# One shift DMA per head group, and the masked attention's value products two key tiles at a time

## The edit

The four DMAs of a group's shift become one. For that the cut maxima are laid out as (part, head, tile) and no longer as (tile, part, head), and one semaphore counts the shifts of all groups. In the masked stage alone, the products of two key tiles are issued one behind the other, at the units with u = 1 and u = 9 of a group, and no longer one key tile at u = 1, 5, 9 and 13; the other two stages keep their order.

```diff
-        self.shift = [sig(f"shift{s}", 16 * T) for s in range(NG)]
+        self.shift = sig("shift", 16)
...
         sp.wait_ge(a.m_sb.sem, a.m_sb.at(G, 1))
-        for t in range(T):
-            sp.dma_start(mem.qst[g][ROWS:KROWS, :, t * P:(t + 1) * P],
-                         mem.mT[t * PARTS * HG:(t + 1) * PARTS * HG, :]).then_inc(a.shift[g].sem, 16)
+        sp.dma_start(mem.qst[g][ROWS:KROWS, :, :].rearrange("a h (t n) -> a (h t) n", t=T), mem.mT[:, :])\
+          .then_inc(a.shift.sem, 16)
...
-    def maxima(G, used=None):
+    def maxima(G):
         act.wait_ge(a.m_ps.sem, a.m_ps.at(G, 1))
-        if used is not None:
-            b, g = used
-            act.wait_ge(a.shift[g].sem, a.shift[g].at(b, 16 * T))
+        if G:
+            act.wait_ge(a.shift.sem, a.shift.at(G))
...
         if u == 0:
-            pe.wait_ge(a.shift[g].sem, a.shift[g].at(b, 16 * T))
+            pe.wait_ge(a.shift.sem, a.shift.at(G + 1))
...
-    def products(G, g, kt):
-        pe.wait_ge(a.p_exp.sem, a.p_exp.at(G, HG * (kt + 1)))
-        if kt == 0:
+    together = 2 if a.masked else 1
+
+    def products(G, g, first):
+        pe.wait_ge(a.p_exp.sem, a.p_exp.at(G, HG * (first + together)))
+        if first == 0:
             pe.wait_ge(a.vg_ready.sem, a.vg_ready.at(G, 1))
             pe.wait_ge(a.ot_sb.sem, a.ot_sb.at(G))
-        for h in range(HG):
-            ins = pe.matmul(ps[h * VW:(h + 1) * VW, OB, :], mem.vg[g % 2][:, kt, h, :], mem.probs[:, kt, h, :],
-                            start=(kt == 0), stop=(kt == T - 1))
-        ins.then_inc(a.pv.sem, 1)
+        for kt in range(first, first + together):
+            for h in range(HG):
+                ins = pe.matmul(ps[h * VW:(h + 1) * VW, OB, :], mem.vg[g % 2][:, kt, h, :], mem.probs[:, kt, h, :],
+                                start=(kt == 0), stop=(kt == T - 1))
+            ins.then_inc(a.pv.sem, 1)
...
-                at = u - HG - LATE + 1
-                if at < 0 and u == LATE - 1 and not (first and g == 0):
-                    products(G - 1, (g - 1) % NG, T - 1)
-                if at >= 0 and at % HG == 0:
-                    products(G, g, at // HG)
+                at = u + 1 - LATE
+                if at == 0 and not (first and g == 0):
+                    products(G - 1, (g - 1) % NG, T - together)
+                if at > 0 and at % (together * HG) == 0:
+                    products(G, g, at // HG - together)
...
     G = B * NG - 1
-    products(G, NG - 1, T - 1)
+    products(G, NG - 1, T - together)
...
-        mparts = mem.mparts[:, 0:T * PARTS * HG].rearrange("p (t a h) -> p t a h", t=T, a=PARTS)
-        hi, mid, lo = (mparts[:, :, i, :] for i in range(PARTS))
+        mparts = mem.mparts[:, 0:T * PARTS * HG].rearrange("p (a h t) -> p a t h", a=PARTS, h=HG)
+        hi, mid, lo = (mparts[:, i, :, :] for i in range(PARTS))
```

More of the change, by code:

```diff
@@ L924, in body @@
                 if u == M_STEP and not (last and g == NG - 1):
-                    maxima(G + 1, (b, g))
+                    maxima(G + 1)
                 if last and (g, u) == HALF_TURN:
```

## The computation

```python
def _L0_xattn_ref(Q, K, V, mask, W_Q, W_K, W_V, W_O):
    B, S, D, H = (4, 512, 256, 16)
    DK = D // H
    ...
    q = _split_heads(Q @ W_Q.T)
    k = _split_heads(K @ W_K.T)
    v = _split_heads(V @ W_V.T)
    scores = jnp.einsum('bhqd,bhkd->bhqk', q, k) / jnp.sqrt(jnp.float32(DK))
    scores = jnp.where(mask == 0, -jnp.inf, scores)
    weights = jax.nn.softmax(scores, axis=-1)
    weights = jnp.nan_to_num(weights, nan=0.0)
    attn = jnp.einsum('bhqk,bhkd->bhqd', weights, v)
    ...
    return attn @ W_O.T
...
x = x + _L0_xattn_ref(_layernorm(x, axis=-1), ctx_1024, ctx_1024, mask_Bx1xSxS2_ik0, ...)
x = x + _L0_ffn_ref(_layernorm(x, axis=-1), ...)
x = x + _L1_xattn_ref(_layernorm(x, axis=-1), ctx_1024, ctx_1024, ...)
x = x + _L1_ffn_ref(_layernorm(x, axis=-1), ...)
```

## The kernel as it stood

| | before |
|---|---|
| median of 3 runs | 1263.18 us |
| lowest, highest | 1259.91, 1266.51 us |
| the profiled execution: time, span | 1255.79 us, 1254.0 us |
| TensorE clock granted, mean of that span | 0.95 |
| PE busy | 1113.0 us (89%) |
| VectorE (DVE) busy | 837.7 us (67%) |
| ScalarE (ACT) busy | 645.2 us (51%) |
| GpSimd (POOL) busy | 211.2 us (17%) |

### Profiler output for the unedited kernel

The page is one execution under the profiler, slowest core; times in us unless marked ns, Lnnn a source line. Parts: engine busy times, 40 slices in busy tenths (PEclk is TensorE's granted clock), DMA queues, the critical chain, the costliest instruction groups (busy, mean ns, idle before and its releaser), DMA issues. The chain is left out here.

```text
span 1254.0 us, 17668 instructions
## 1 busy us (share of the span) xinstructions
PE 1113.0 (89%) x5550; PEld 538.4 (43%) x5578; DVE 837.7 (67%) x2112; ACT 645.2 (51%) x1341; POOL 211.2 (17%) x273
## 2 busy tenths in 40 slices
PE   7889999999897999999868999996979999998390
PEld 4423343334453233333365666664523333335370
DVE  5888777777478899898671222123789988876732
ACT  3446666666543676667713333331527767675250
POOL 3310000000143000000203122211520010102154
PEclk9989999999999899999968999998979999999795
DMA  8953212220048443432391041103883422201064
GB/s 256 318 177 106 81 48 51 85 52 1 1 170 285 110 109 95 129 100 69 97 356 38 27 164 31 28 10 103 268 268 78 106 60 78 72 11 59 28 174 143
DMA packets 102867, 139.40 MB, mean 111 GB/s; under 512 B 11188, under 2 KB 84792, under 8 KB 101368
## 3 DMA queue, kind: packets, MB, share of 16 engines
q1 hardware_dynamic: 98696, 128.04, 33.2%
q0 software_dynamic: 4080, 10.23, 3.1%
HBM read 86.30 MB, written 52.17 MB: 110 GB/s over the span
## 5 line engine op out<-in xcount | busy, mean ns | idle before, releaser
L889 ACT ACTIVATE r<-ps 128x512 f32<-128x512 f32 x768 | 428.0, 600 | 213.1 <-PE ps L975 124.0
L377 DVE TENSOR_REDUCE m<-ps 128x1 f32<-128x512 f32 x512 | 320.4, 682 | 36.6 <-PE ps L962 36.5
L975 PE MATMUL ps<-r 99*128 99x512 bf16 x768 | 292.9, 387 | 12.3 <-DMA r<-mT 6.3
L962 PE MATMUL ps<-r 96*128 96x512 bf16 x720 | 282.2, 393 | 14.2 <-DVE m L377 5.5
L989 PE MATMUL ps<-r 128*32 128x512 f32 x1536 | 205.0, 606 | 5.8 <-ACT r L889 3.3
L373 DVE CUSTOM_DVE_ANT_0 r<-ps,r 128x512 bf16<-128x512 f32 x256 | 170.0, 690 | 53.8 <-PE ps L962 53.1
L975 PEld LDWEIGHTS ps<-r 99*128 99x128 bf16 x768 | 74.4, 98 | 221.2 <-ACT r L889 157.9
L962 PEld LDWEIGHTS ps<-r 96*128 96x128 bf16 x720 | 71.0, 99 | 99.4 <-DVE m L377 27.1
L865 POOL COPY r<-r 128x256 f32<-128x256 f32 x48 | 19.0, 400 | 527.6 <-PE ps L989 527.6
L1662 DVE COPY r<-ps 128x512 f32<-128x512 f32 x46 | 31.8, 691 | 90.3 <-PE ps L1709 90.3
L657 PE MATMUL ps<-r,w 128*128 128x512 f32 x192 | 89.0, 601 | 0.5 <-issue 0.5
(11 more groups left out here) (152 smaller groups left out, 1192.3 us busy)
## 6 DMA issues: line engine op xcount, KB each, us to landing
r<-q_parts SPq DMA_DIRECT2D x48, 384.0 KB, 4.2
r<-k_parts SPq DMA_DIRECT2D x48, 384.0 KB, 5.1
k_parts<-r SPq DMA_DIRECT2D x24, 384.0 KB, 3.3
q_parts<-r SPq DMA_DIRECT2D x24, 384.0 KB, 3.2
r<-in_w SPq DMA_DIRECT2D x16, 512.0 KB, 3.5
r<-in_w SPq DMA_DIRECT2D x8, 1024.0 KB, 14.9
k_parts<-r SPq DMA_DIRECT2D x24, 256.0 KB, 3.2
q_parts<-r SPq DMA_DIRECT2D x24, 256.0 KB, 3.2
```

Source lines behind the costliest of these rows:

```text
L377: ins = dve.tensor_reduce(out, mem.ps[:, bank, :], AX.X, ALU.max)
L889: act.activation(mem.probs[:, u // HG, u % HG, :], ps[:, ST + (UNITS * g + u) % DEEP, :], ACT.Exp, scale=SCALE).then_inc(a.p_exp.sem, 1)
L962: pe.matmul(ps[:, led_bank(n), :], mem.qst[g][0:ROWS, h, t * P:(t + 1) * P], mem.kst[g][0:ROWS, h, :], start=True, stop=True).then_inc(a.s ...
L975: ins = pe.matmul(out, mem.kst[g][0:KROWS, h, kt * P:(kt + 1) * P], mem.qst[g][0:KROWS, h, :], start=True, stop=not a.masked)
```

## On the chip

Change in run time: -0.41%.

| | before | after |
|---|---|---|
| median of 11 runs each, side by side | 1262.22 us | 1257.65 us |
| lowest, highest | 1259.11, 1266.51 us | 1254.55, 1262.72 us |
| ratio after to before, 95% interval | | 0.9959 [0.9947, 0.9972] |
| the profiled execution: time, span | 1255.79 us, 1254.0 us | 1262.72 us, 1261.0 us |

The change makes the kernel 0.41% faster by the ratio, 5.2 us of 1262.2, with an interval of 3.5 to 6.7 us (the two medians lie 4.6 us apart). The two profiled executions stand the other way round: that of after is the slowest of its eleven runs. Most of the difference lies in code that the change doesn't touch: from the last exponential to the end it is 118.6 us after and 113.2 before, and from the last group of the second attention to the third attention's first maxima copy 322.2 and 319.5.

The account below looks back on a forecast made before the run. The prediction took TensorE to set the masked stage's pace and to wait for the shift seven times; 5 us from paired products and 6 us from the shift sum to -11 us, giving 1252 us, range 1244 to 1262 us.

Parts of the forecast that it names:

- 5 from the products: Masked stage: 32 pairs of bursts x 0.21 = 6.7 us, less 2 us for VectorE's lag, leaves 5 us.
- The outcome to which it gave 0.70: Whole kernel: faster by over 0.5%, chance 0.70; within 0.5% had 0.23 and slower 0.07.
- The masked stage is bound by TensorE: Masked stage: TensorE sets the pace; ScalarE and VectorE idle for its tiles, 81.5 and 51.0 us of 265.
- A pair of bursts: Masked stage, two bursts back to back: one entry of 0.09 us saved plus some 0.12 us, 2 pairs per group.
- The overlap inside: Masked stage, within a pair: staggered start and end of the four heads, estimated to save some 0.12 us.
- VectorE's lag takes 2 us back: Masked stage: VectorE catches up once in eight units, not four; its side work may stall TensorE, 2 us off.
- lands sooner and saves 6 us: Shift: queue occupied a quarter of 2.96 us, rows some 2.2 us sooner; 6 us expected from TensorE's seven waits.
- 7 x 2.2 = 15.4 us: Shift: ceiling on the saving, seven TensorE waits, 13.6 us in all, each at most 2.2 us shorter.
- Unmasked attentions gain nothing else: The two unmasked attentions: no gain besides the shift's; outside TensorE's seven waits the shift has landed in time.

## Review

### Why the prediction held in direction and range, and where its sum failed

The prediction had the kernel at 1252 us in a range of 1244 to 1262; it took 1257.65 us, 1262.22 before. The direction and the range held. The sum did not: it gave a gain of 11 us, 5 from the products and 6 from the shift, and 5.2 us came (3.5 to 6.7). That the time still lies in the range is owed to the products and to the range's width of 18 us; the reasoning on the shift did not earn it. The outcome to which it gave 0.70, faster by over 0.5%, was not the one that came either: the measured gain is 0.41%, with 0.28 to 0.53% as its interval.

**What made the kernel faster.** The products in pairs, in the masked stage. With them alone the kernel took 0.9965 [0.9954, 0.9977] of the time before, 4.4 us less, and with the one shift DMA alone 1.0001 [0.9986, 1.0015]. The whole change is at 0.9959 [0.9947, 0.9972].

**The masked stage is bound by TensorE: right.** ScalarE and VectorE still sit idle there for its tiles, 75.4 and 53.0 us of 265, so what TensorE saves can come off the stage.

**A pair of bursts (the products of two key tiles, one behind the other) saves 0.21 us: right, 0.23 measured.** A burst starts 0.09 us later than another matmul would, and this entry is there once in a pair, not twice. The overlap inside was put at 0.12 us as an estimate; the pair takes 1.86 us instead of twice 1.00, which is 0.14. The Trainium skill, "TensorEngine Tiling (Array Packing)", Key Properties, has TensorE drained when the tiling mode changes; by that rule fewer changes between the full array and its 32-column parts save time. The trace agrees, with the 0.09 us for each entry.

**VectorE's lag takes 2 us back: the mechanism right, the size too small.** While TensorE works for a group it also makes the score tiles of a later group, of which VectorE takes the row maxima; call them look-ahead scores. They have three PSUM banks, so one that VectorE has not read in time holds TensorE up. Groups 1 to 14 of the masked stage have 28 pairs, worth 28 x 0.23 = 6.4 us, and 3.1 us came (228.88 to 225.83), so 3.4 us were given back there. The places can be read from the trace, as time over the ordinary step of 0.22 us:

- the first unit of each later batch, three times 0.62 us. The banks are counted modulo 3 and a batch has 64 units, so here TensorE leads VectorE by one unit and not by three, and normalising the group before, 0.83 us, is enough to make it late. With this job cut to 0.34 us the score came 0.50 us sooner;
- one score each in groups 6 and 10, 0.27 us, behind the residual and the preparation of the next batch's mask;
- three scores in group 2, 1.23 us together, of which 0.13 was there before. VectorE prepares a mask tile of 0.42 us between every two maxima there.

These sum up to 3.5 us. VectorE is a little quicker than the prediction took it to be: 0.69 us is the duration of one maximum, but back to back they start 0.61 us apart, so it gains on a unit of 0.66 us between its side jobs. The prediction had named cutting the maxima and normalising as the side work. It had not named the mask's preparation, which stands at places worth 1.6 us; that it is the cause there is read from the trace and not shown by a run. Over the whole stage 4.1 us came, where 5 had been expected.

**The shift, which moves the maxima into the stacked queries, lands sooner and saves 6 us: wrong, this is the failed step.** TensorE's wait stayed: 1.84, 2.13 and 1.76 us at the three stage starts, 1.93, 1.89 and 1.95 before. Two readings of the profile failed:

- The 13.6 us in 7 waits were taken as seven moments. The line sums TensorE's matmuls and its weight loads. These are the two halves in the answer on the tile mT of the kernel before:

```profile
who waited for it (us, times):
  PEld ps L975: 7.3, 3
  PE ps L975: 6.3, 4
```

  It is one wait at each of the three stage starts, seen on both, and one of 0.57 us in the last group of the third attention. The ceiling was 6.3 us, not 13.6 or the 7 x 2.2 = 15.4 us that the prediction allowed, and a forecast of 6 would have taken nearly all of it.

- The queue's issue time was taken for the thing waited for. At a stage's start two loads of 384 KB stand in front of the shift, and the shift's data waits behind theirs. At the start of the third stage its first 256-byte packet moved 3.2 us after the issue with four DMAs and 3.3 us with one, whereas in mid-stage it moves after 1.4 us. With the shift issued ahead of these loads it moved after 1.5 us and no wait was left. The Trainium skill, "DMA: Bandwidth & Descriptors", Queues, rings and completion order, says that each DMA engine consumes the descriptors of its ring in order; the trace agrees, as the shift's packets came when the loads in front of it had been worked off. In mid-stage the rows landed 2.0 us sooner, 1.65 and not 3.68 us after the issue, but in the kernel before the transposed scores that need them start 4.5 to 6.5 us after it (4.1 in the last group of the two unmasked attentions), so next to nothing came of it.

**Unmasked attentions gain nothing else: right.** From group 1 to group 15 they take 184.13 and 180.27 us, before 184.24 and 180.40; the 0.1 us in each is the last group's shift, whose maxima come latest.

### What to carry to other kernels

Before a DMA is made cheaper to issue, read what stands in front of it in the queue and whether the engines are busy at that moment: here a quarter of the issue time changed nothing, and an earlier place in the order took the whole wait of 1.9 us away. Before a stretch is compared between two kernels, count that it holds the same work in both: one burst moved out of it looked like 1.0 us saved. A count of waits in a list by releaser can hold one moment twice, once for the matmul and once for its weight load, so divide by moments, not by entries. Where an engine works in two modes, group the work of one mode, but look at who used the gaps: an engine whose step is nearly as long as the bottleneck's (maxima start 0.61 us apart at the closest, and a unit of TensorE takes 0.66 us here) has hardly anywhere else to make up for its side jobs.

### What the runs showed of the hardware

A wait at a stage's start can be worth less than its length, because TensorE's clock is low there: in all six traces the granted clock was 0.50 when an attention's first unit began. These are windows around the start of the third stage (stretch, its length, busy us of each engine, the granted clock, DMA share, GB/s), first of the kernel before, then after:

```profile
930.00:936.00 6.00, 4.05 (x8) 0.71 (x8) 5.09 (x9) 0.00 (x0) 0.00 (x0) 0.50 0.89 223
936.00:940.20 4.20, 4.20 (x11) 1.44 (x12) 2.73 (x4) 2.62 (x5) 0.00 (x0) 0.50 0.60 154
940.20:955.00 14.80, 14.66 (x85) 4.51 (x83) 13.31 (x29) 11.08 (x23) 0.40 (x1) 1.00 0.33 83
```

```profile
930.00:936.00 6.00, 4.24 (x9) 0.91 (x9) 4.73 (x8) 0.00 (x0) 0.00 (x0) 0.50 1.07 261
936.00:944.20 8.20, 8.20 (x24) 2.17 (x23) 5.36 (x11) 4.43 (x8) 0.00 (x0) 0.50 0.18 38
944.20:955.00 10.80, 10.66 (x63) 3.12 (x62) 9.21 (x19) 8.27 (x17) 0.40 (x1) 1.00 0.40 112
```

The granted clock fell to 0.50, that is 1.2 GHz, at 926.5 us before and at 927.1 us after, each time while TensorE stood idle for VectorE's maxima (2.75 us until 928.6, and 2.26 us until 928.2), and it came back to 1.00 (2.4 GHz) at 940.2 us in one execution and at 944.2 in the other, while both began with the attention's first unit at 935.4 to 935.9. The first group is 12.28 us long in the one and 14.43 in the other, with the same instructions in the same order; the difference is as large as the whole wait for the shift.

With the shift issued ahead of the loads the first unit of the third stage begins at 928.2 us, and the half-clock stretch ends at 936.0; this group takes 14.45 us. At the three stage starts 5.4, 5.8 and 7.8 us ran at 0.50 from the first unit on, in the kernel before 3.9, 6.1 and 4.3, and in the kernel after 4.1, 6.5 and 8.8. From a stage's first maxima copy to its second it is then 14.14, 13.58 and 14.28 us with the shift ahead, before 16.30, 15.04 and 14.24, and after 15.23, 15.71 and 16.12. Beside the kernel before, nothing was left in the third stage of the 2 us gained ahead of the first unit; beside the kernel after, 1.1 to 2.1 us were left at each start. These are single executions, and the low stretch differs from one to the other, so how much is left on average stays open; the timed runs don't settle it.
